# Weight staging of a fused attention and FFN layer: four load buffers per stream, issued three steps ahead, in place of two

### What does this kernel compute?

```python
def _attn(x):                        # x: (16, 2048, 1024) f32, 16 heads, rank 64
    latent = einsum('btc,rc->btr', x, basis_w)
    head_mats = 0.5 * (core + core.T)[None] / 16 + (head_residual - mean(head_residual, 0))
    att = einsum('bhts,bus->bhtu', einsum('btr,hrs->bhts', latent, head_mats), latent) / 8
    att = softmax(where(causal, att, -inf))
    v = x @ v_w.T + v_b
    return (att @ v) @ o_w.T + o_b

def _binarize(w):                    # value: alpha * sign(w), row by row
    return mean(abs(w), axis=1, keepdims=True) * sign(w)

def _ffn(x):                         # w1: (4096, 1024), w2: (1024, 4096)
    h = gelu(einsum('bsd,hd->bsh', x, _binarize(w1)) + b1, approximate=False)
    return einsum('bsh,dh->bsd', h, _binarize(w2)) + b2

x = layernorm(x + _attn(x))
x = layernorm(x + _ffn(x))
```

### What was edited?

Each of the two load streams gets four buffers, with a semaphore each, instead of two. The new ones lie in `outb[1]`, `ubuf[1]` and `y2t`. The loads are moved into functions of their own: three of each stream are issued ahead of the loop, and each step issues the loads of the step three later before its own reduction and sign. At the border from w1 to w2 three loads are again issued ahead of the second loop. The sign buffers and the stores stay at two. The first later users of `ubuf[1]` and `outb[1]` also wait for the loads. The bytes moved and the arithmetic stay as they are.

```diff
--- before.py
+++ after.py
@@ -66,7 +66,8 @@
 SEMS = ["pe", "act", "dve", "pool",
         "d_pre", "d_lat0", "d_lat1", "d_hm",
         "d_xr0", "d_xr1", "d_st0", "d_st1",
-        "d_wn0", "d_wn1", "d_wt0", "d_wt1",
+        "d_wn0", "d_wn1", "d_wn2", "d_wn3",
+        "d_wt0", "d_wt1", "d_wt2", "d_wt3",
         "g_xt0", "g_xt1", "g_sw10", "g_sw11", "g_sw20", "g_sw21",
         "g_wl", "g_swW0", "g_swW1"]
 
@@ -169,13 +170,16 @@
     sw1b = [sb(f"sw1b{i}", [128, CC, 512], FP8) for i in range(2)]
     sw2b = [sb(f"sw2b{i}", [128, 2, C], FP8) for i in range(2)]
     y2t = sb("y2t", [128, CC, c.HF], F32)[:]
-    if FC * c.HF // 2 >= 4 * C:
+    if FC * c.HF // 2 >= 4 * C and CC * c.HF >= 2 * C:
         _hb32 = hbuf[:].rearrange("p a b -> p (a b)").bitcast(F32)
-        wna = [_hb32[:, C * i:C * (i + 1)] for i in range(2)]
-        wnt = [_hb32[:, C * (2 + i):C * (3 + i)] for i in range(2)]
+        _y32 = y2t[:].rearrange("p a b -> p (a b)")
+        wna = [_hb32[:, 0:C], _hb32[:, C:2 * C],
+               outb[1][:, 0:C], ubuf[1][:, 0:C]]
+        wnt = [_hb32[:, 2 * C:3 * C], _hb32[:, 3 * C:4 * C],
+               _y32[:, 0:C], _y32[:, C:2 * C]]
     else:
-        wna = [sb(f"wna{i}", [128, C], F32)[:] for i in range(2)]
-        wnt = [sb(f"wnt{i}", [128, C], F32)[:] for i in range(2)]
+        wna = [sb(f"wna{i}", [128, C], F32)[:] for i in range(4)]
+        wnt = [sb(f"wnt{i}", [128, C], F32)[:] for i in range(4)]
     _x2t16 = x2T[:].rearrange("p a b -> p (a b)")
     wsg = [_x2t16[:, C * i:C * (i + 1)] for i in range(2)]
 
@@ -242,8 +246,8 @@
         "negm_ready": 0, "x2_ready": 0, "x2T_ready": 0, "h_done": 0,
     }
     pre = {'sw1_blk': {}, 'sw2_blk': {}, 'al1_ready': {}}
-    wn_free = [0, 0]
-    wt_free = [0, 0]
+    wn_free = [0, 0, 0, 0]
+    wt_free = [0, 0, 0, 0]
     sg_free = [0, 0]
 
     def emit_preamble():
@@ -359,33 +363,59 @@
 
     def gen_preambleB():
...
         idx = 0
         sg1 = [(a, b) for b in range(c.F // C) for a in range(CC)]
-        for i in range(FC):
-            par = i % 2
+        wn_counts = {}
+        wt_counts = {}
+
+        def load_wna1(i):
+            par = i % 4
             sem = f"d_wn{par}"
             fw = [("dve", wn_free[par])] if wn_free[par] else []
             P.op("sync", lambda e, i=i, par=par: e.dma_start(
                 out=wna[par], in_=w1n[128 * i:128 * (i + 1), :]),
                 waits=fw, inc=sem, incn=16)
+            wn_counts[i] = P.c(sem)
+
+        def load_wnt1(t):
+            a, b = sg1[t]
+            par = t % 4
+            sem = f"d_wt{par}"
+            fw = [("act", wt_free[par])] if wt_free[par] else []
+            P.op("scalar", lambda e, a=a, b=b, par=par: e.dma_start(
+                out=wnt[par], in_=w1t[128 * a:128 * (a + 1),
+                                      C * b:C * (b + 1)]),
+                waits=fw, inc=sem, incn=16)
+            wt_counts[t] = P.c(sem)
+
+        LOOK = 3
+        for i in range(min(LOOK, FC)):
+            load_wna1(i)
+            load_wnt1(i)
+        for i in range(FC):
+            if i + LOOK < FC:
+                load_wna1(i + LOOK)
+                load_wnt1(i + LOOK)
+            par = i % 4
             P.op("vector", lambda e, i=i, par=par: e.tensor_reduce(
                 al1c[:, i:i + 1], wna[par], axis=AX.X, op=ALU.add,
                 apply_absolute_value=True),
-                waits=[(sem, P.c(sem))], inc="dve")
+                waits=[(f"d_wn{par}", wn_counts[i])], inc="dve")
             P.op("vector", lambda e, i=i: e.tensor_scalar(
                 al1c[:, i:i + 1], al1c[:, i:i + 1], 1.0 / C, None,
                 op0=ALU.mult), waits=[("dve", P.c("dve"))], inc="dve")
@@ -393,9 +423,17 @@
             pre["al1_ready"][i] = P.c("dve")
             if i < len(sg1):
                 a, b = sg1[i]
-                sign_stage(w1t[128 * a:128 * (a + 1), C * b:C * (b + 1)],
-                           sw1scr[128 * a:128 * (a + 1), C * b:C * (b + 1)],
-                           idx)
+                wsem = f"g_swW{i % 2}"
+                P.op("scalar", lambda e, par=par, sp=i % 2: e.sign(
+                    wsg[sp], wnt[par]),
+                    waits=[(f"d_wt{par}", wt_counts[i]),
+                           (wsem, sg_free[i % 2])], inc="act")
+                wt_free[par] = P.c("act")
+                P.op("gpsimd", lambda e, a=a, b=b, sp=i % 2: e.dma_start(
+                    out=sw1scr[128 * a:128 * (a + 1), C * b:C * (b + 1)],
+                    in_=wsg[sp]), waits=[("act", P.c("act"))],
+                    inc=wsem, incn=16)
+                sg_free[i % 2] = P.c(wsem)
                 if (i + 1) % CC == 0:
                     pre["sw1_blk"][(i + 1) // CC - 1] = (
                         P.c("g_swW0"), P.c("g_swW1"))
@@ -406,32 +444,65 @@
             if b not in pre["sw1_blk"]:
                 pre["sw1_blk"][b] = pre["sw1_ready"]
 
-        for j in range(CC * (c.F // C)):
+        wn2c = {}
+        wt2c = {}
+
+        def load_wna2(j):
             i, b = divmod(j, c.F // C)
-            par = j % 2
+            par = j % 4
             sem = f"d_wn{par}"
             P.op("sync", lambda e, i=i, b=b, par=par: e.dma_start(
                 out=wna[par], in_=w2n[128 * i:128 * (i + 1),
                                       C * b:C * (b + 1)]),
                 waits=[("dve", wn_free[par])], inc=sem, incn=16)
+            wn2c[j] = P.c(sem)
+
+        def load_wnt2(t):
+            par = t % 4
+            sem = f"d_wt{par}"
+            fw = [("act", wt_free[par])] if wt_free[par] else []
+            P.op("scalar", lambda e, t=t, par=par: e.dma_start(
+                out=wnt[par], in_=w2t[128 * t:128 * (t + 1), :]),
+                waits=fw, inc=sem, incn=16)
+            wt2c[t] = P.c(sem)
+
+        NW2 = CC * (c.F // C)
+        for j in range(min(3, NW2)):
+            load_wna2(j)
+            load_wnt2(j)
+        for j in range(NW2):
+            if j + 3 < NW2:
+                load_wna2(j + 3)
+                load_wnt2(j + 3)
+            i, b = divmod(j, c.F // C)
+            par = j % 4
             if b == 0:
                 P.op("vector", lambda e, i=i, par=par: e.tensor_reduce(
                     al2c[:, i:i + 1], wna[par], axis=AX.X, op=ALU.add,
                     apply_absolute_value=True),
-                    waits=[(sem, P.c(sem))], inc="dve")
+                    waits=[(f"d_wn{par}", wn2c[j])], inc="dve")
             else:
                 P.op("vector", lambda e, par=par: e.tensor_reduce(
                     consts[:, 1:2], wna[par], axis=AX.X, op=ALU.add,
                     apply_absolute_value=True),
-                    waits=[(sem, P.c(sem)), ("dve", P.c("dve"))],
+                    waits=[(f"d_wn{par}", wn2c[j]), ("dve", P.c("dve"))],
                     inc="dve")
                 P.op("vector", lambda e, i=i: e.tensor_add(
                     al2c[:, i:i + 1], al2c[:, i:i + 1], consts[:, 1:2]),
                     waits=[("dve", P.c("dve"))], inc="dve")
             wn_free[par] = P.c("dve")
             if j < FC:
-                sign_stage(w2t[128 * j:128 * (j + 1), :],
-                           sw2scr[128 * j:128 * (j + 1), :], idx)
+                wsem = f"g_swW{j % 2}"
+                P.op("scalar", lambda e, par=par, sp=j % 2: e.sign(
+                    wsg[sp], wnt[par]),
+                    waits=[(f"d_wt{par}", wt2c[j]),
+                           (wsem, sg_free[j % 2])], inc="act")
+                wt_free[par] = P.c("act")
+                P.op("gpsimd", lambda e, t=j, sp=j % 2: e.dma_start(
+                    out=sw2scr[128 * t:128 * (t + 1), :],
+                    in_=wsg[sp]), waits=[("act", P.c("act"))],
+                    inc=wsem, incn=16)
+                sg_free[j % 2] = P.c(wsem)
                 if (j + 1) % 2 == 0:
                     pre["sw2_blk"][(j + 1) // 2 - 1] = (
                         P.c("g_swW0"), P.c("g_swW1"))
@@ -442,6 +513,8 @@
             waits=[("dve", P.c("dve"))], inc="dve")
         pre["sw2_ready"] = (P.c("g_swW0"), P.c("g_swW1"))
         pre["al2_ready"] = P.c("dve")
+        pre["wn_done2"] = P.c("d_wn2")
+        pre["wn_done3"] = P.c("d_wn3")
         for b in range(FC // 2):
             if b not in pre["sw2_blk"]:
                 pre["sw2_blk"][b] = pre["sw2_ready"]
@@ -732,7 +805,9 @@
                     ub[:, c.W5 * coh:c.W5 * (coh + 1)], srcp[:, 0:c.W5],
                     ob_b[:, c.W5 * coh:c.W5 * (coh + 1)]),
                     waits=[("pe", ym), (f"d_xr{par}", st_["xr_load"][par]),
-                           ("dve", u_free[par])], inc="dve")
+                           ("dve", u_free[par]),
+                           ("d_wn3", pre.get("wn_done3", 0) if par else 0)],
+                    inc="dve")
                 P.op("vector", lambda e, ub=ub, coh=coh, par=par: e.tensor_add(
                     ub[:, c.W5 * coh:c.W5 * (coh + 1)],
                     ub[:, c.W5 * coh:c.W5 * (coh + 1)],
@@ -923,7 +998,9 @@
```

(25 more changed lines are left out.)

### What does the profiler show before the change?

One profiled execution on the slowest core, in us unless ns is written; L12 is line 12 of the kernel. 1 busy time (PEld: TensorE's weight loads), 2 busy tenths in 40 slices (PEclk: granted clock), 3 DMA queues, 4 the chain that ended last, 5 costly groups with the idle time before them and its releaser, 6 DMA issues.

```text
span 3822.0 us, 36846 instructions; the slowest of 8 cores (3791.8 to 3822.0 us)
## 1 busy us (share of the span) xinstructions
PE 2303.2 (60%) x12698; PEld 1212.0 (32%) x12698; DVE 1320.3 (35%) x2058; ACT 1193.9 (31%) x1455; POOL 92.8 (2%) x158
## 2 busy tenths in 40 slices
PE   1211256674767667676666666675767667676665
PEld 0000033432434333332334333432424333332343
DVE  1444533353242422324242433353242423324200
ACT  0222213340344324462223123331345324462210
POOL 1001000000000000000000000000000000000000
PEclk9555578887878787897877777887878788897877
DMA  6677613321313212222133223321313212221233
GB/s 111 191 197 207 177 50 84 89 75 47 98 53 91 69 53 70 66 69 64 52 84 102 76 57 78 94 73 50 88 55 87 69 51 61 73 66 61 75 108 105
DMA packets 331548, 327.25 MB, mean 86 GB/s; under 512 B 16621, under 2 KB 304365, under 8 KB 331370
## 3 DMA queue, kind: packets, MB, share of 16 engines
q1 hardware_dynamic: 293146, 270.24, 23.9%
q0 software_dynamic: 29008, 21.11, 3.9%
q10 hardware_dynamic: 9216, 33.56, 2.9%
HBM read 310.96 MB, written 25.17 MB: 88 GB/s over the span
## 4 chain that ended last, share of the span: by engine, by line
PE 42%; DMA 24%; DVE 15%; ACT 11%; issue 6%; POOL 1%; DVEq 0%; ACTq 0%; SPq 0%; POOLq 0%
PE pF L888 11%; PE pSX L833 9%; DMA sw2b<-sw2scr 8%; ACT Pp L612 7%; DMA sw1b<-sw1scr 6%; DMA hbuf<-w2t 4%; PE pO L628 4%; DMA hbuf<-w1t 4%; PE pSW L718 3%; PE pSW L578 3%; PE pO L510 3%; PE pO L632 3%; DVE bnsc L690 2%; PE pSX L578 2%; DVE lrec L638 2%
## 5 line engine op out<-in xcount | busy, mean ns | idle before, releaser
L888 PE MATMUL pF<-hbuf,sw2b 128*128 128x256 bf16 x4096 | 659.3, 317 | 200.2 <-DMA sw2b<-sw2scr 193.7
L833 PE MATMUL pSX<-x2T,sw1b 128*128 128x256 bf16 x4096 | 508.9, 282 | 153.8 <-DMA sw1b<-sw1scr 136.9
L888 PEld LDWEIGHTS pF<-hbuf,sw2b 128*128 128x128 fp8e4 x4096 | 442.5, 112 | 436.2 <-issue 306.6
L833 PEld LDWEIGHTS pSX<-x2T,sw1b 128*128 128x128 fp8e4 x4096 | 384.5, 100 | 278.5 <-issue 210.7
L612 ACT ACTIVATE Pp<-pSW,negmc 128x1024 bf16<-128x1024 f32 x320 | 356.3, 1113 | 245.6 <-DVE pSW L593 95.7
L589 DVE SCALAR_TENSOR_TENSOR pSW<-pSW,masks 128x512 f32<-128x512 f32 x128 | 89.5, 699 | 917.9 <-PE pSW L582 906.8
L612 ACT ACTIVATE Pp<-pSX,negmc 128x1024 bf16<-128x1024 f32 x320 | 355.8, 1112 | 108.2 <-PE pO L632 65.6
L849 ACT ACTIVATE hbuf<-pSX,b1c_s,al1c 128x256 bf16<-128x256 f32 x512 | 287.3, 564 | 253.4 <-PE pSX L833 252.9
L628 PE MATMUL pO<-Pp,Vt 128*65 128x512 bf16 x640 | 294.9, 461 | 114.9 <-ACT Pp L612 114.7
L578 PE MATMUL pSW<-qp,latd 64*128 64x512 bf16 x320 | 145.6, 455 | 335.8 <-ACT qp L568 169.8
L632 PE MATMUL pO<-Pp,Vt 128*65 128x512 bf16 x640 | 284.6, 445 | 0.0
(11 more groups left out here) (97 smaller groups left out, 2047.1 us busy)
## 6 DMA issues: line engine op xcount, KB each, us to landing
sw2b<-sw2scr SPq DMA_DIRECT2D x512, 256.0 KB, 2.7
sw1b<-sw1scr SPq DMA_DIRECT2D x128, 512.0 KB, 4.1
hbuf<-w1t ACTq DMA_DIRECT2D x32, 512.0 KB, 5.4
hbuf<-w1n SPq DMA_DIRECT2D x32, 512.0 KB, 5.8
xres<-hs SPq DMA_DIRECT2D x32, 512.0 KB, 4.1
hbuf<-w2n SPq DMA_DIRECT2D x32, 512.0 KB, 5.6
hbuf<-w2t ACTq DMA_DIRECT2D x32, 512.0 KB, 4.8
out<-outb SPq DMA_DIRECT2D x32, 512.0 KB, 2.6
```

What stands on the lines that cost most here:

```text
L833: bank=bank, toff=toff: e.matmul(bank[:, 0:HF], sw1b[par][:, k, 128 * cl:128 * cl + 128], x2T[:, k, toff:toff + HF], start=(k == 0), stop= ...
L888: stp=stp: e.matmul(bank[:, boff:boff + HF], sw2b[par][:, hcl, 128 * dc:128 * dc + 128], hbuf[:, hc, :], start=stt, stop=stp),
```

### How long did it take before?

| | |
|---|---|
| time, median of 3 runs | 3817.83 us (3816.97 to 3821.31) |
| profiled execution, its time | 3823.83 us |
| its span, slowest core (all: 3791.8 to 3822.0) | 3822.0 us |
| PE busy | 2303.2 us, 60% |
| DVE busy | 1320.3 us, 35% |
| ACT busy | 1193.9 us, 31% |
| PE in the chain that ended last | 42% |
| DMA in the chain that ended last | 24% |
| of it, DMA hbuf<-w1t and hbuf<-w2t | 4% and 4% |

### Faster or slower?

Run time went down by 1.9%.

| | before | after |
|---|---|---|
| time, median of 10 runs each | 3825.43 us | 3749.99 us |
| ratio of after to before | | 0.9813, 95% interval 0.9784 to 0.9841 |
| span of the profiled execution, slowest core | 3822.0 us | 3747.1 us |
| first matmul of the first output projection, mean of 8 cores | 475.0 us | 399.1 us |
| span behind that matmul, mean of 8 cores | 3331.0 us | 3337.3 us |

A forecast was written before the change was run, and what follows sets the result against it. The prediction took one-at-a-time transposed loads in the FFN weight staging as the bound: 365 us would become 266 / 0.92 = 290 us, limited by DMA bandwidth, saving 75 us, with the rest unchanged. Forecast 3743 us, range 3710 to 3788.

The forecast's parts named there:

- What bounded the opening stage: FFN weight staging until about 467 us: ScalarE's queue holds one transposed load at a time, 365 us for 64 steps.
- All of the gain lies on the path: First output projection and all FFN work follow the staging: all 75 us count, the remaining some 3350 us keep their work.
- The new length of the stage: FFN weight staging: 266 us with DMA engines fully busy, taken at 0.92 busy as 290 us, down from 365 us.
- holes from the attention pieces and the border: In the staging's queues: attention pieces and the w1-to-w2 restart without lookahead leave DMA engines 0.92 busy.
- the name of the next bound: Staging after the change: DMA bandwidth, 266 us, ends last, against VectorE about 175 us and sign buffers 211 us.
- the ring of the two sign buffers: Staging's sign, store issue and landing: 6.6 us for two steps, 3.3 us a step, 211 us, below the bandwidth bound.
- The way to the other side: Staging: six loads in flight only lengthen landings; stage stays near 365 us, kernel 3825 us; chances same 0.04, slower 0.03.

### Why was the prediction right, and where a step of it was not?

The forecast was 3743 us, 3710 to 3788; measured were 3749.99 us, and 72 us were won where 75 were expected.

**What bounded the opening stage.** The prediction said that ScalarE's queue held one transposed load at a time, because each load stood behind the sign of the step before, and that the staging of the FFN weights, not the attention beside it, set when the rest could begin. This is the main cause, and the runs show it. With the transposed loads alone issued ahead in four buffers the kernel took 3766.3 us, 0.985 of the time before; with the w1n and w2n loads alone issued ahead it took 0.9992 of it, no change that can be measured. With both streams left at two buffers and only the load of the next step put ahead of this step's work it took 3765.99 us, again 0.985, which is 0.79 of the gain of 0.0187. The first output projection began 70.3 us earlier in that run, of the 75.9 us of the whole change, and SyncE's loads kept their waits and their order among themselves. So the place of the load in ScalarE's program brought most of it. What the deeper load buffers add is the rest at most, and the intervals of the two ratios overlap (0.9833 to 0.9871 and 0.9784 to 0.9841). No run has two load buffers together with four sign buffers, so whether the depth is needed there stays open. The page "DMA: Bandwidth & Descriptors" of the Trainium skill, under "Rules for kernel authors", advises to issue a DMA early, compute, and wait late; the run with two buffers agrees.

**All of the gain lies on the path.** It was said that the output projection and all FFN work come behind the staging and keep their time. The output projection of the first chunk began 75.9 us earlier on the mean of the cores, and the span behind it was 3331.0 us before and 3337.3 us after, on the slowest core 3340.7 and 3340.6 us.

**The new length of the stage.** Expected were 266 us for fully busy DMA engines, from a busy share of 0.73 over 365 us, and 0.92 of that rate, 290 us, 75 us less than before. The share in the changed kernel was 0.92 (110 to 380 us), and the output projection came 75.9 us earlier. That 0.92 came out is luck: it was a guess at holes from the attention pieces and the border, and most of what is missing had another cause, as the next paragraph shows. One size in the prediction was off without effect on the sum: the 365 us held 60 of the 64 steps, not all, so that a step took 6.1 us and not 5.7. The signs of the four others ran before, at 50 to 63 us. The 290 us are then 4.8 us a step, and 4.9 us were measured (60 signs from 103.9 to 391.3 us).

**The step that failed is the name of the next bound.** The prediction held the bandwidth of the DMA engines to be what ends last, with the missing 0.08 put down to attention pieces and to the border from w1 to w2, and it priced the ring of the two sign buffers (sign, issue of the store, landing of the store) at 3.3 us a step, with a landing of 5 us read from the kernel before. But with fuller engines the stores landed later as well: in a median of 7.6 us for w1 and 7.8 us for w2 in 110 to 340 us. With the chain's 1.07 us for a sign and 0.47 us of issue that is (1.07 + 0.47 + 7.6) / 2 = 4.6 us a step, more than the 266 / 60 = 4.4 us of fully busy engines; single landings in the chain took 9 to 11 us, one 23.5 us. So the ring ended last, and not the bandwidth. The chain of waits of the changed kernel runs from store to sign to store, and the signs waited 163 us for stores. With two sign buffers more and nothing else changed the kernel took 3718.24 us, 0.9719 of the time before, 36 us less than the change alone by the ratios; the DMA engines' share rose from 0.92 to 1.00 (110 to 330 us), and a step took 4.4 us. So the ring held most of the missing 0.08. The attention pieces stand in the same programs in that kernel and leave no hole that the share shows. The border is a real but small one: where the changed kernel goes over to w2, in 230 to 245 us, the share is 0.84, and with four sign buffers it is 0.86 (205 to 220 us); no run took it away.

**The way to the other side.** It was feared that six loads in flight would only land later, at the same rate. They did land later, 7.1 us in place of 5.4 us for a block of w1t, but the rate rose from 202 to 250 GB/s, as the engines had a quarter of their time free. At a share of 1.00, with four sign buffers, a block of w1t took 12.2 us to land (110 to 340 us), at 277 GB/s.

### What carries over to other kernels?

A load that stands behind the compute of the step before in its engine's program is alone in flight in its queue, as here with two buffers ready for it; move its issue ahead of that compute first, and add buffers after. When several rings of buffers share the DMA engines, price the rings that were not widened with the landing time that the fuller engines will give, not with the one read before. A DMA share of 0.92 is not yet proof of a bandwidth bound: look whether the chain of waits names one ring again and again, and widen that ring alone.

### What did the runs show of the hardware that was not expected?

The rate at full share could be read from the stage before, whose engines were busy three quarters of the time. Rate over share was 202 / 0.73 = 277 GB/s there, 250 / 0.92 = 272 GB/s in the changed kernel, 252 / 0.89 = 283 GB/s with two buffers and the load one step ahead, and with four sign buffers the rate was 277 GB/s at a share of 1.00. The share is good to a few hundredths only: with four sign buffers it reads 1.02 in 110 to 200 us.

Fuller engines made all weight transfers land later, also those of a stream that was left alone. With the transposed loads alone in four buffers the DMA share was 0.88 (110 to 330 us) in place of 0.74. The untouched w1n and w2n blocks then landed in 6.6 and 6.5 us in place of 5.8 and 5.4 us (110 to 340 us), and VectorE's waits for them went from 48.7 to 100.2 us. With the w1n and w2n loads alone in four buffers the share stayed at 0.74, and the transposed blocks landed as before (5.2 and 5.1 us against 5.5 and 4.8 us). So here the price came with the share and not with the depth of a queue. The stores show it most: in 110 to 340 us those of w1 and w2 landed in 5.5 and 4.4 us before, in 7.6 and 7.8 us in the changed kernel, and in 12.5 and 12.6 us at full share.
